# Summing the first batch's states on TensorE, ten of them weighed by GpSimd, with a shifted order of steps

## The chip, the cores and the metric

One core of a Trainium2 chip runs the whole program. The metric is the device time of one execution in microseconds (us); before the change the median of three runs is 1412.09 us. TensorE (PE) multiplies matrices into PSUM, VectorE (DVE) and ScalarE (ACT) work on SBUF and PSUM, GpSimd (POOL) on SBUF alone, and SyncE (SP) issues most of the DMAs. Each engine runs its own list of instructions in order; semaphores tie the lists together.

## What is computed

Eight batches of 750 x 256 inputs pass three layers. A token layer joins two rows, normalises them, multiplies by W and applies a relu: 375 rows of 256 per batch. A state-space layer follows, and then a mixture of eight experts with sigmoid gates above 0.5 (256 to 1024 to 256 each). The middle layer is where the change lies:

```
u = causal_conv(proj_u) + conv_b ;  delta = softplus(proj_delta)
for n in 32 states:                       # along 375 times, for 256 channels
    h_n = scan(h_n * exp(delta * A_n) + B_n * u)
y = u * D + sum_n C_n * h_n
out = y @ W_out.T ;   x = x + out
```

## The kernel before

The 256 channels lie as two halves (h = 0, 1) of 128 partitions, times along the free axis, so each step on a half is 128 x 375. For every state n VectorE multiplies the broadcast row B_n with u (`drive`, L1095), scans it against the decay (`scan`, L1101) in PSUM, and multiplies it by the row C_n into one of four slots of `hs` (`weigh`, L1111). ScalarE makes the decays, exp(delta * A_n), into three buffers (L761). GpSimd adds each weighed state to `y` (L1265). SyncE loads the rows B_n and C_n into two buffers each (`row`, L339); row n waits until the buffer's last user, state n-2, is done.

Around this runs the expert layer. A phase f has 64 steps (eight experts, eight parts each): TensorE makes Z (`first`, L554), ScalarE applies the relu twice, to full and to half precision (L780, L782), GpSimd takes their difference (`low`, L1277), and three steps later TensorE multiplies all that into O (`second`, L568). While phase f computes the experts of batch f, the middle layer of batch f+1 is done beside it (the mixer), and the token layer of batch f+2. An order written out by hand ties them: each piece has a step number (AT_..., X_..., H_... and others at the head of the file), `timeline` says which steps of which batch stand ahead of which expert step, and TensorE, ScalarE and GpSimd each walk through it. VectorE and SyncE have their own order by states (TOK_SUM, H_ROWS, GATE_ROWS and so on), tied to the others by semaphores. The mixer of the next batch runs six steps ahead of the experts (TURN = 70, a phase being 64).

The first batch has no experts beside it. Its 32 states run from about 42 us on; beside them the 16 weight tensors are prepared: ScalarE squares one with a sum (L810), TensorE adds the sum over the partitions (`total`, L537), ScalarE copies it out (L815), GpSimd raises it to a power for the scale (`weight_scale`, L1303), ScalarE scales to half precision (L822) and scales the raw copy (L830), and GpSimd subtracts the two in halves of 1024 columns (`weight_low`, L1315). For the four tensors in BY_VECTOR, VectorE does the last two at once (L1125). At the end of the states come the output products (AT_OUT, L470), the residual and its statistics (L1043 on VectorE), the transposition (AT_T2), and phase 0.

Of the kernel before, what the change touches and what calls it, by code (L numbers as in the profile page):

```python
# [89 lines left out]

def timeline(f, s, left):

    parts = [(f, s + TURN, False)] if s + TURN < POST else []
    if left:
        parts.append((f + 1, s + TURN - 64, left > 1))
    if left > 1 and s + TURN >= 128 - EARLY:
        parts.append((f + 2, s + TURN - 128, False))
    return parts


PARITY = {True: (0, 1, 0), False: (1, 0)}
# [7 lines left out]
BY_VECTOR = (2, 5, 8, 11)  # L109
# [10 lines left out]
def build(nc, x, x_t, tok_w, tok_b, chan, win, wout, bg, w1, w2, b2, out):  # L120
    with ExitStack() as ctx:
# [130 lines left out]

        totals = [O[:, 0, 0:1], O[:, 1, 0:1]]
        total_b = Z[:, 1, 0:E]
# [13 lines left out]
        def rows(tile):  # L268
# [12 lines left out]
            ab_done dve_passed pool_passed ones_ready gamma_done sp_first act_first delta_first""".split()  # L281
# [9 lines left out]
        def wait(eng, name, value):  # L291

            if not isinstance(value, int) or value > 0:
                eng.wait_ge(S[name], value)

# [12 lines left out]
        def _(sp):  # L308
# [81 lines left out]
        def _(pe):  # L390
# [70 lines left out]
            def behind(b, s):  # L461

                bank = C[:, :]
                for n, tiles in enumerate(((0, 1), (2,))):
                    if s == AT_OUT[n]:
                        if n == 0:
                            pe.wait_ge(S["y_added"], NS * (b + 1))
                        for j in tiles:
                            for k in range(DH):
                                last = mm(bank[0:P, (j % 2) * D:(j % 2) * D + D], y[:, k, j * P:(j + 1) * P],  # L470
                                          wout_s[:, k, :], start=(k == 0), stop=(k == DH - 1))
                        last.then_inc(S["out_psum"], 1)
                    if s == AT_B2[n]:
                        if n == 0:
                            pe.wait_ge(S["gwt_ready"], b + 1)
                        for j in tiles:
                            last = mm(bank[0:P, (j % 2) * D:(j % 2) * D + D], gwt[:, j * P:(j + 1) * P], b2_s[:, :],
                                      start=True, stop=True)
                        last.then_inc(S["b2_psum"], 1)
                for h in range(DH):  # L480
                    if s == AT_T2[h]:
                        pe.wait_ge(S["xhat2_ready"], b + 1)
                        transposes(bank, xh, h, 128).then_inc(S["xT2_psum"], 1)
# [33 lines left out]
            def chore(b, s):  # L517

                if s in BEHIND:
                    release()  # L520
                    behind(b, s)
                    held.append((behind_out, b, s))
# [63 lines left out]
            def phase(f, par, left, old):  # L586

                for s in range(STEPS):
                    for b, t, more in timeline(f, s, left):
# [34 lines left out]
            for t in range(-EARLY, TURN):  # L624
                chore(0, t)
                chore_ahead(1, t)
                for n in range(1, 2 * E):
                    if t == at_tensor(n) + TO_TOTAL:
                        total(n)
                if t == 2:  # L630
                    total_bias()
                if t == 10:
                    pe.wait_ge(S["bias_total"], 1)
# [12 lines left out]
        def _(act):  # L646
# [66 lines left out]
            def behind(b, s, par):  # L713
# [4 lines left out]
                if s == AT_OUT[1]:  # L718
                    act.wait_ge(S["out_psum"], 2 * b + 2)
                    fn(xh[:, 2, :], bank[0:P, 0:D], ACT.Copy).then_inc(S["out_ready"], 1)  # L720
                for h in range(DH):
                    if s == AT_T2[h]:
                        act.wait_ge(S["xT2_psum"], DH * b + h + 1)
                        fn(x2[par][0][:, h, :], bank[:, 0:T], ACT.Copy, scale=XS).then_inc(S["x2hi_ready"], 1)
# [143 lines left out]
            for t in range(-EARLY, TURN):  # L868
# [3 lines left out]
                if t >= 64 - EARLY:  # L872
# [6 lines left out]
                if t == 3:  # L879
# [6 lines left out]
            def phase(f, par, left, old):  # L886
                for s in range(STEPS):
                    for n, (b, t, more) in enumerate(timeline(f, s, left)):
                        mixer(b, t, more, PARITY[s + TURN < POST][n] ^ par)
# [12 lines left out]
        def _(dve):  # L902
# [117 lines left out]
            def boundary(b):  # L1020
# [6 lines left out]
                for k in range(KC):  # L1027
                    for h in range(DH):
# [8 lines left out]
                        tap.then_inc(S["tap_done"], 1)  # L1037

# [48 lines left out]
            def drive(b, n, h):  # L1087
# [5 lines left out]
                if n > 0 or not (isinstance(b, int) and b == 0):  # L1093
# [3 lines left out]
            def scan(b, n, h):  # L1097
# [6 lines left out]
            def weigh(b, n, h):  # L1104

# [14 lines left out]
            def weight_low(t):  # L1120
# [5 lines left out]
                                       op1=ALU.subtract).then_inc(S["wlo_vector"], 1)  # L1126

            def batch(b, par, more, after):
# [52 lines left out]
                weigh(b, NS - 1, 1)  # L1181
                if more:
                    boundary(b + 1)
# [47 lines left out]
        def _(pool):  # L1231
# [19 lines left out]

            def mixer(b, s, more, par):
# [5 lines left out]
                for n in range(NS):  # L1258
                    if s == at_add(n):
# [95 lines left out]
            for t in range(-EARLY, TURN):  # L1355
                mixer(0, t, True, 0)
                if t >= 64 - EARLY:
# [20 lines left out]
            def phase(f, par, left, old):  # L1378
                for s in range(STEPS):
                    for n, (b, t, more) in enumerate(timeline(f, s, left)):  # L1380
                        mixer(b, t, more, PARITY[s + TURN < POST][n] ^ par)
# [50 lines left out]
```

## Time and profile before

| | us |
|---|---|
| median of three runs (lowest, highest) | 1412.09 (1411.76, 1412.41) |
| the profiled execution | 1413.6 |
| its span, first to last instruction | 1411.8 |
| TensorE busy in the span | 1209.2 |
| VectorE, ScalarE, GpSimd busy | 1108.3, 1092.8, 1106.0 |
| mean granted clock of TensorE, share of 2.4 GHz | 0.925 |

A busy share over the whole span mixes stages with different limits. The rows further down are therefore cut by stage: busy time by engine in a stretch, waits with what ended them, and single instructions with their start, their length and, in brackets, the idle time before them and what ended it.

### The profile page before, as it was taken

How to read it: one execution, taken by the hardware profiler on the slowest of the kernel's cores; microseconds unless marked ns; L12 is line 12 of the kernel's file. 1: busy time of each engine (PE TensorE's matmuls, PEld its weight loads, DVE VectorE, ACT ScalarE, POOL GpSimd, SP SyncE). 2: the span in 40 equal slices, each digit the busy share in tenths (PEclk: the TensorE clock that was granted, in tenths of full speed). 3: DMA queues.
4: the chain of work that ended last, by engine and by line, in shares of the span. 5: the costliest groups of instructions: out<-in, count | busy, mean ns of one | idle time of the engine just before them, and what ended most of it. 6: DMA issues, size and time to landing. Idle time of an engine off the chain costs nothing.

```text
span 1411.8 us, 27299 instructions
## 1 busy us (share of the span) xinstructions
PE 1209.2 (86%) x8444; PEld 874.9 (62%) x8444; DVE 1108.3 (79%) x1996; ACT 1092.8 (77%) x2019; POOL 1106.0 (78%) x1072
## 2 busy tenths in 40 slices
PE   6113245999999999999999999999999999999997
PEld 4012123676767676667677776767676776777775
DVE  3889959898899889997989799988999899920000
ACT  2878655788878888788888887888878888966675
POOL 1587674898789878987889779987898889975554
PEclk8555556999999999999999999999999999999999
DMA  8384523434243424442543334342444244400000
GB/s 263 103 253 148 164 54 100 110 92 96 71 118 100 98 67 118 107 99 52 125 117 88 78 91 123 91 101 63 119 103 93 57 107 109 104 2 12 1 1 12
DMA packets 98998, 134.55 MB, mean 95 GB/s; under 512 B 9700, under 2 KB 96167, under 8 KB 98846
## 3 DMA queue, kind: packets, MB, share of 16 engines
q1 hardware_dynamic: 92286, 122.23, 34.4%
q10 hardware_dynamic: 6560, 10.49, 2.3%
q8 instruction: 71, 1.16, 0.3%
q14 instruction: 81, 0.66, 0.2%
HBM read 128.84 MB, written 3.84 MB: 94 GB/s over the span
## 4 chain that ended last, share of the span: by engine, by line
PE 37%; issue 21%; POOL 21%; ACT 5%; DVE 4%; DMA 1%; POOLq 1%; ACTq 0%; DVEq 0%
PE O L568 16%; PE Z L554 16%; POOL y L1265 8%; POOL fa L1277 7%; POOL fa L1288 4%; PE C L403 2%; DVE hs L1111 1%; ACT fa L782 1%; DVE V L1101 1%; ACT decay L761 1%; PE C L420 1%; PE C L470 1%; DMA brow<-bc_kept 1%; ACT fa L780 1%; POOL w_lo L1315 1%
## 5 line engine op out<-in xcount | busy, mean ns | idle before, releaser
L568 PE MATMUL O<-w_hi,fa 128*128 128x256 f16 x3072 | 577.7, 273 | 19.4 <-POOL fa L1277 19.3
L1277 POOL TENSOR_TENSOR fa<-fa 128x375 f16<-128x375 f32 x512 | 448.7, 888 | 141.8 <-ACT fa L782 140.4
L1101 DVE TENSOR_TENSOR_SCAN V<-decay,V 128x375 f32<-128x375 f32 x512 | 476.7, 931 | 42.5 <-ACT decay L761 42.3
L1265 POOL TENSOR_TENSOR y<-y,hs 128x750 f32<-128x750 f32 x256 | 422.2, 1649 | 102.6 <-DVE hs L1111 102.3
L780 ACT ACTIVATE fa<-Z,hb_s,zs 128x375 f32<-128x375 f32 x512 | 345.0, 674 | 126.5 <-PE Z L554 126.0
L568 PE MATMUL O<-w_lo,fa 128*128 128x256 f16 x1536 | 419.3, 273 | 0.0
L568 PEld LDWEIGHTS O<-w_hi,fa 128*128 128x128 f16 x3072 | 301.1, 98 | 93.5 <-POOL fa L1277 33.1
L782 ACT ACTIVATE fa<-Z,hb_s,zs 128x375 f16<-128x375 f32 x512 | 345.7, 675 | 2.2 <-PE O L568 2.2
L761 ACT ACTIVATE decay<-dl,chan_s 128x374 f32<-128x374 f32 x512 | 285.0, 616 | 10.8 <-DVE V L1101 10.3
L1095 DVE TENSOR_TENSOR V<-brow,V 128x375 f32<-128x375 f32 x512 | 268.9, 525 | 15.5 <-DMA brow<-bc_kept 15.1
L1111 DVE TENSOR_TENSOR hs<-crow,V 128x375 f32<-128x375 f32 x512 | 273.5, 534 | 3.8 <-DMA crow<-bc_kept 3.5
L554 PE MATMUL Z<-x2a,w_hi 128*128 128x375 f16 x1024 | 249.8, 327 | 9.3 <-ACT fa L782 8.8
L554 PE MATMUL Z<-fa,w_hi 128*128 128x375 f16 x1024 | 246.9, 324 | 6.4 <-ACT fa L782 3.3
L568 PEld LDWEIGHTS O<-w_lo,fa 128*128 128x128 f16 x1536 | 150.0, 98 | 37.3 <-issue 0.3
L554 PE MATMUL Z<-x2a,w_lo 128*128 128x375 f16 x512 | 167.0, 326 | 0.0
L554 PE MATMUL Z<-fa,w_lo 128*128 128x375 f16 x512 | 165.5, 323 | 0.0
L1288 POOL TENSOR_TENSOR fa<-fa 125x256 f32<-125x256 f32 x192 | 145.7, 787 | 2.3 <-ACT fa L791 2.3
L554 PEld LDWEIGHTS Z<-x2a,w_hi 128*128 128x128 f16 x1024 | 99.3, 99 | 63.8 <-ACT fa L782 14.2
L554 PEld LDWEIGHTS Z<-fa,w_hi 128*128 128x128 f16 x1024 | 98.8, 99 | 59.0 <-issue 9.5
L537 PE MATMUL O<-ssq,fa 128*128 128x1 f32 x32 | 9.0, 351 | 95.2 <-ACT w_hi L810 90.0
L791 ACT ACTIVATE fa<-O,gcur 125x256 f32<-125x256 f32 x192 | 77.4, 487 | 2.7 <-PE O L568 2.7
L537 PEld LDWEIGHTS O<-ssq,fa 128*128 128x128 f32 x32 | 7.8, 303 | 101.3 <-ACT w_hi L810 81.5
(161 smaller groups left out, 978.7 us busy)
## 6 DMA issues: line engine op xcount, KB each, us to landing
brow<-bc_kept SPq DMA_DIRECT2D x256, 187.5 KB, 3.1
crow<-bc_kept SPq DMA_DIRECT2D x256, 187.5 KB, 3.1
x_tok<-in_x SPq DMA_DIRECT2D x42, 125.0 KB
xu<-in_x_t SPq DMA_DIRECT2D x21, 250.0 KB, 3.5
fa<-in_w ACTq DMA_DIRECT2D x4, 1024.0 KB, 6.4
w_hi<-in_w ACTq DMA_DIRECT2D x3, 1024.0 KB, 7.3
w_lo<-in_w ACTq DMA_DIRECT2D x3, 1024.0 KB, 11.0
out<-fa SPq DMA_DIRECT2D x8, 375.0 KB
```

The lines of the kernel that those rows point to most:

```text
L554: last = mm(Z[:, s % ZR, 0:T], w1p[wp][:, e, k, j * 128:(j + 1) * 128], x2[par][xp][:, k, :], start=(n == 1), stop=(n == 3 * DH))
L568: last = mm(O[:, b, cols], hp[hq][:, s % HR, t * P:t * P + 128], w2p[wp][:, e, j, :], start=(j == 0 and n == 0 and t != 1), stop=(j == HJ ...
L761: fn(decay[:, n % DR, h, 1:T], dl[:, h, 1:T], ACT.Exp, scale=a_s[:, h, n:n + 1]).then_inc(S["decay_ready"], 1)
L780: fn(h32[:, s % HR, :], Z[:, s % ZR, 0:T], ACT.Relu, **args)
L782: fn(hp[0][:, s % HR, 0:T], Z[:, s % ZR, 0:T], ACT.Relu, **args).then_inc(S["relu_done"], 1)
L791: fn(tmp[:, t, :], O[0:P, b, cols], ACT.Copy, scale=gcur[:, t, e:e + 1]).then_inc(S["evac_done"], 1)
L1095: v.tensor_tensor(drv[:, h, :], brow[:, n % 2, :], u[:, h, :], ALU.mult).then_inc(S["driven"], 1)
L1101: v.tensor_tensor_scan(drv[:, h, :], decay[:, n % DR, h, :], drv[:, h, :], 0.0, ALU.mult, ALU.add).then_inc(S["scan_done"], 1)
L1111: v.tensor_tensor(hs[:, n % SL, h, :], crow[:, n % 2, :], drv[:, h, :], ALU.mult).then_inc(S["weighed"], 1)
L1265: g.tensor_tensor(y[:, :, :], y[:, :, :], hs[:, n % SL, :, :], ALU.add).then_inc(S["y_added"], 1)
L1277: g.tensor_tensor(hp[1][:, s % HR, 0:T], h32[:, s % HR, :], hp[0][:, s % HR, 0:T], ALU.subtract).then_inc(S["lo_done"], 1)
L1288: g.tensor_tensor(acc[:, t, :], acc[:, t, :], tmp[:, t, :], ALU.add).then_inc(S["acc_done"], 1)
```

## The change

For batch 0 alone the sum over the states moves to TensorE: `add_state` multiplies each weighed state by the identity and accumulates in the two banks of Z (`y_sum`), which the experts don't use yet. VectorE adds the total to y once (`first_whole`), inside the boundary to batch 1 after its first two taps, and the output products wait for that. Every third state from 2 to 29 (BY_POOL, ten states) is not weighed by VectorE: its scan writes into `hs`, and GpSimd multiplies it there by C_n (`first_weigh`). Loads of C's rows, the slots of `hs` and the drives wait accordingly. The second output group and the second transposition of batch 0 use a bank of their own (`second_bank`). Tensors 5 and 11 leave BY_VECTOR. The bias total moves from a bank of Z to O.

Many step numbers move, for all batches: the statistics of the tokens one step earlier on GpSimd (X_POWER 21 to 20), the first token product one later, also the third transposition, the projections, the softplus, the gate's exponential (two), the gates' rows and bias. And phase 0 begins with batch 1's mixer fewer steps ahead: `behind_first` starts four steps behind the old order and catches up by one step in every eight.

```diff
-AT_TOK, AT_T1 = (22, 27, 32), (33, 37, 42)
-AT_BC, AT_DELTA, AT_U = 44, (46, 47), (49, 51)
-AT_ABS, AT_EXP, AT_LN = 48, 49, 50
+AT_TOK, AT_T1 = (23, 27, 32), (33, 37, 43)
+AT_BC, AT_DELTA, AT_U = 45, (47, 48), (50, 52)
+AT_ABS, AT_EXP, AT_LN = 49, 50, 51
...
-AT_GEXP, AT_WT, AT_B2 = 70, 76, (78, 80)
-AT_GATES, AT_INIT = 76, 82
+AT_GEXP, AT_WT, AT_B2 = 72, 77, (79, 81)
+AT_GATES, AT_INIT = 77, 82
...
-X_HALVES, X_VAR, X_POWER = (1, 3, 5, 7, 9, 11), 12, 21
+X_HALVES, X_VAR, X_POWER = (1, 3, 5, 7, 9, 11), 12, 20
...
-X2_ROWS, X2_LOW, GATE_SUM, GATE_ROWS = 0, 3, 4, 6
+X2_ROWS, X2_LOW, GATE_SUM, GATE_ROWS = 0, 3, 4, 7
-FIRST_ROWS, FIRST_LOW, FIRST_GATE_SUM, FIRST_GATE_ROWS = 0, 1, 3, 4
+FIRST_ROWS, FIRST_LOW, FIRST_GATE_SUM, FIRST_GATE_ROWS = 0, 1, 2, 4
...
+LATE = 4
+def behind_first(s):
+    return s + TURN - 64 - max(LATE - s // 8, 0)
...
-    parts = [(f, s + TURN, False)] if s + TURN < POST else []
-    if left:
-        parts.append((f + 1, s + TURN - 64, left > 1))
+    parts = [(0, f, s + TURN, False)] if s + TURN < POST else []
+    if isinstance(f, int) and f == 0:
+        parts += [(1, 1, t, True) for t in range(behind_first(s - 1) + 1, behind_first(s) + 1)]
+    elif left:
+        parts.append((1, f + 1, s + TURN - 64, left > 1))
...
-BY_VECTOR = (2, 5, 8, 11)
+BY_VECTOR = (2, 8)
+BY_POOL = tuple(range(2, NS - 2, 3))
...
+        def second_bank(b, n):
+            return Z[:, 0, :] if n == 1 and isinstance(b, int) and b == 0 else C[:, :]
...
-        total_b = Z[:, 1, 0:E]
+        total_b = O[:, 1, 8:8 + E]
+        y_sum = Z[:, :, 0:T]
...
-                if n >= 2 or not (isinstance(b, int) and b == 0):
+                if g and isinstance(b, int) and b == 0:
+                    if n >= 2:
+                        wait_weighed(sp, n - 2)
+                elif n >= 2 or not (isinstance(b, int) and b == 0):
                     sp.wait_ge(S["weighed" if g else "driven"], 2 * (NS * b + n - 1))
...
+            def add_state(n):
+                wait_weighed(pe, n)
+                for h in range(DH):
+                    last = mm(y_sum[:, h, :], ident[:, :], hs[:, n % SL, h, :], start=(n == 0), stop=(n == NS - 1))
+                last.then_inc(S["y_added"], 1)
...
             for t in range(-EARLY, TURN):
+                for n in range(NS):
+                    if t == at_add(n):
+                        add_state(n)
                 chore(0, t)
...
-                v.tensor_tensor_scan(drv[:, h, :], decay[:, n % DR, h, :], drv[:, h, :], 0.0, ALU.mult,
+                kept = drv[:, h, :]
+                if isinstance(b, int) and b == 0 and n in BY_POOL:
+                    if n >= SL:
+                        dve.wait_ge(S["y_added"], n - SL + 1)
+                    kept = hs[:, n % SL, h, :]
+                v.tensor_tensor_scan(kept, decay[:, n % DR, h, :], drv[:, h, :], 0.0, ALU.mult,
...
+            def first_whole():
+                dve.wait_ge(S["y_start"], 1)
+                dve.wait_ge(S["y_added"], NS)
+                v.tensor_tensor(y[:, :, :], y[:, :, :], y_sum, ALU.add).then_inc(S["y_whole"], 1)
...
+            def first_weigh(n):
+                pool.wait_ge(S["scan_done"], 2 * (n + 1))
+                pool.wait_ge(row_in[1][n % 2], 16 * (n // 2 + 1))
+                g.tensor_tensor(hs[:, n % SL, :, :], hs[:, n % SL, :, :],
+                                crow[:, n % 2, :].unsqueeze(1).broadcast_to([128, DH, T]),
+                                ALU.mult).then_inc(S["pool_weighed"], 1)
...
+                    if s == at_add(n) - 1 and isinstance(b, int) and b == 0 and n in BY_POOL:
+                        first_weigh(n)
-                    if s == at_add(n):
+                    if s == at_add(n) and not (isinstance(b, int) and b == 0):
```

## Rows read from the trace of the kernel before

**Rows 1.** Stages: stretch, length; busy of five engines, granted clock, DMA share, GB/s.

```profile
42.00:199.30 157.30, 36.02 (x82) 21.38 (x82) 137.00 (x227) 119.96 (x148) 116.27 (x74) 0.50 0.54 157
199.30:210.80 11.50, 5.82 (x12) 3.63 (x12) 5.12 (x10) 1.11 (x3) 7.77 (x14) 0.50 0.08 23
210.80:359.50 148.70, 128.94 (x861) 91.19 (x862) 134.25 (x249) 111.26 (x215) 113.53 (x107) 0.91 0.40 95
359.50:510.20 150.70, 145.39 (x1051) 105.80 (x1049) 137.78 (x248) 124.73 (x243) 129.51 (x127) 1.00 0.39 97
```

**Rows 2.** Waits, 42 to 199.3 us: waiting line, releaser: us in total, times, longest.

```profile
DVE V L1101 <- ACT decay L761: 9.0, 4, 4.9
...
ACT w_hi L822 <- POOL s_w L1303: 14.9, 8, 3.8
```

**Rows 3.** Groups by line, 42 to 199.3 us: busy us, mean ns, idle before.

```profile
L1125 DVE SCALAR_TENSOR_TENSOR w_lo<-fa,s_w,w_hi 128x2048 f16<-128x2048 f32 x2 | 6.1, 3048 | 0.0
...
L1265 POOL TENSOR_TENSOR y<-y,hs 128x750 f32<-128x750 f32 x31 | 51.1, 1649 | 31.9 <-DVE hs L1111 31.6
...
L1315 POOL TENSOR_TENSOR w_lo<-w_lo,w_hi 128x1024 f16<-128x1024 f32 x10 | 21.5, 2154 | 1.8 <-ACT w_lo L830 1.8
...
L830 ACT ACTIVATE fa<-fa,s_w 128x2048 f32<-128x2048 f32 x4 | 8.0, 1992 | 0.0
```

**Rows 4.** Timeline of VectorE, states of batch 0: start us, length us, instruction.

```profile
73.21 0.93 DVE L1101 TENSOR_TENSOR_SCAN V<-decay,V 128x375 f32<-128x375 f32 x1
74.05 0.52 DVE L1095 TENSOR_TENSOR V<-brow,V 128x375 f32<-128x375 f32 x1
74.49 0.53 DVE L1111 TENSOR_TENSOR hs<-crow,V 128x375 f32<-128x375 f32 x1
74.94 0.41 DVE L921 BATCH_NORM_STATS2 stx<-x_tok 125x6 f32<-125x256 f32 x1
...
197.78 0.93 DVE L1101 TENSOR_TENSOR_SCAN V<-decay,V 128x375 f32<-128x375 f32 x1
198.75 0.55 DVE L1111 TENSOR_TENSOR hs<-crow,V 128x375 f32<-128x375 f32 x1
```

**Rows 5.** Timeline of TensorE: a projection and the output products of batch 0.

```profile
175.95 2.87 PE L420 MATMUL C<-xT,win_s 128*128 128x375 f32 x4 [2.27 <-ACT xT L682]
...
203.75 3.75 PE L470 MATMUL C<-wout_s,y 128*125 128x256 f32 x8 [13.74 <-POOL y L1265]
```

**Rows 6.** DMA issues of the page: count, KB each, median us to landing.

```profile
crow<-bc_kept SPq DMA_DIRECT2D x256, 187.5 KB, 3.1
```

**Rows 7.** Timeline of VectorE: the residuals of batches 0, 1 and 2.

```profile
210.78 0.96 DVE L1043 TENSOR_TENSOR h<-h,xh 125x768 f32<-125x768 f32 x1 [6.38 <-ACT xh L720]
...
359.48 0.96 DVE L1043 TENSOR_TENSOR h<-h,xh 125x768 f32<-125x768 f32 x1 [5.20 <-ACT xh L720]
...
510.22 0.96 DVE L1043 TENSOR_TENSOR h<-h,xh 125x768 f32<-125x768 f32 x1 [5.14 <-ACT xh L720]
```

**Rows 8.** Timeline of GpSimd and TensorE where the experts of phase 0 start.

```profile
227.80 1.77 POOL L1265 TENSOR_TENSOR y<-y,hs 128x750 f32<-128x750 f32 x1 [1.95 <-DVE hs L1111]
...
236.18 1.77 POOL L1265 TENSOR_TENSOR y<-y,hs 128x750 f32<-128x750 f32 x1 [2.83 <-DVE hs L1111]
...
238.96 0.27 PE L568 MATMUL O<-w_hi,fa 128*128 128x256 f16 x1 [1.33 <-POOL fa L1277]
```

**Rows 9.** Timeline, stalls in phases 0 and 1, on three engines.

```profile
276.08 0.94 DVE L1101 TENSOR_TENSOR_SCAN V<-decay,V 128x375 f32<-128x375 f32 x1 [3.73 <-ACT decay L761]
...
423.80 0.87 POOL L1242 TENSOR_TENSOR xrs<-xve,nhalf 125x3 f32<-125x3 f32 x1
...
426.34 0.49 PE L554 MATMUL Z<-fa,w_hi 128*128 128x375 f16 x2 [1.07 <-ACT fa L782]
...
465.72 0.40 PE L413 MATMUL C<-ident,sp_s 125*128 125x125 f32 x2 [0.89 <-DVE sp_s L965]
```

**Rows 10.** Waits of VectorE from 376 to 517 us.

```profile
DVE V L1101 <- ACT decay L761: 4.0, 4, 2.5
```

More of the change, by code:

```diff
@@ L87, in at_add, with done_by @@
     return at_state(n) + (3 if n < 3 else 1 if n >= NS - 3 else 2)
+LATE = 4
+def behind_first(s):
+    return s + TURN - 64 - max(LATE - s // 8, 0)
 def timeline(f, s, left):
-    parts = [(f, s + TURN, False)] if s + TURN < POST else []
-    if left:
-        parts.append((f + 1, s + TURN - 64, left > 1))
+    parts = [(0, f, s + TURN, False)] if s + TURN < POST else []
[3 more added lines that the diff above has]
+        parts.append((1, f + 1, s + TURN - 64, left > 1))
     if left > 1 and s + TURN >= 128 - EARLY:
-        parts.append((f + 2, s + TURN - 128, False))
+        parts.append((2, f + 2, s + TURN - 128, False))
     return parts
-PARITY = {True: (0, 1, 0), False: (1, 0)}
 def at_tensor(t):
     return 0 if t == 1 else 1 + (t - 2) * 50 // (2 * E - 2)
-BY_VECTOR = (2, 5, 8, 11)
+BY_VECTOR = (2, 8)
+BY_POOL = tuple(range(2, NS - 2, 3))
+def done_by(n, pool):
+    return sum((k in BY_POOL) == pool for k in range(n + 1))
 AT_LOAD = {6: 9, 7: 9, 8: 10, 9: 13, 10: 17, 11: 21, 12: 31, 13: 35, 14: 38, 15: 42}
@@ L294, in wait, with wait_weighed @@
                 eng.wait_ge(S[name], value)
+        def wait_weighed(eng, n):
+            if n in BY_POOL:
+                eng.wait_ge(S["pool_weighed"], done_by(n, True))
+            else:
+                eng.wait_ge(S["weighed"], 2 * done_by(n, False))
         consts = [(chan_s, chan),
@@ L465, in behind @@
                     if s == AT_OUT[n]:
+                        bank = second_bank(b, n)
                         if n == 0:
                             pe.wait_ge(S["y_added"], NS * (b + 1))
+                            if isinstance(b, int) and b == 0:
+                                pe.wait_ge(S["y_whole"], 1)
                         for j in tiles:
@@ L482, in behind @@
                         pe.wait_ge(S["xhat2_ready"], b + 1)
-                        transposes(bank, xh, h, 128).then_inc(S["xT2_psum"], 1)
+                        transposes(second_bank(b, h), xh, h, 128).then_inc(S["xT2_psum"], 1)
                 if s == AT_GATE:
@@ L521, in chore @@
                     behind(b, s)
-                    held.append((behind_out, b, s))
+                    if not (isinstance(b, int) and b == 0 and s in (AT_OUT[0], AT_T2[0])):
+                        held.append((behind_out, b, s))
             def chore_ahead(b, s):
@@ L588, in phase @@
                 for s in range(STEPS):
-                    for b, t, more in timeline(f, s, left):
+                    for _, b, t, more in timeline(f, s, left):
                         chore(b, t)
@@ L629, in _ @@
                         total(n)
-                if t == 2:
+                if t == 3:
+                    pe.wait_ge(S["total_ready"], 2)
                     total_bias()
-                if t == 10:
+                if t == 5:
                     pe.wait_ge(S["bias_total"], 1)
@@ L719, in behind @@
                     act.wait_ge(S["out_psum"], 2 * b + 2)
-                    fn(xh[:, 2, :], bank[0:P, 0:D], ACT.Copy).then_inc(S["out_ready"], 1)
+                    fn(xh[:, 2, :], second_bank(b, 1)[0:P, 0:D], ACT.Copy).then_inc(S["out_ready"], 1)
                 for h in range(DH):
@@ L723, in behind @@
                         act.wait_ge(S["xT2_psum"], DH * b + h + 1)
+                        bank = second_bank(b, h)
                         fn(x2[par][0][:, h, :], bank[:, 0:T], ACT.Copy, scale=XS).then_inc(S["x2hi_ready"], 1)
@@ L887, in phase @@
                 for s in range(STEPS):
-                    for n, (b, t, more) in enumerate(timeline(f, s, left)):
-                        mixer(b, t, more, PARITY[s + TURN < POST][n] ^ par)
+                    for ahead_by, b, t, more in timeline(f, s, left):
+                        mixer(b, t, more, (ahead_by % 2) ^ par)
                     experts(f, s, old)
@@ L1037, in boundary @@
                         tap.then_inc(S["tap_done"], 1)
+                        if k == 0 and h == 1 and isinstance(b, int) and b == 1:
+                            first_whole()
             def residual(b, par):
@@ L1092, in drive @@
                     dve.wait_ge(S["tap_done"], KC * DH * b + DH * (KC - 1) + h + 1)
-                if n > 0 or not (isinstance(b, int) and b == 0):
+                if isinstance(b, int) and b == 0:
+                    if n - 1 in BY_POOL:
+                        dve.wait_ge(S["scan_done"], 2 * (n - 1) + h + 1)
+                    elif n > 0:
+                        dve.wait_ge(S["weighed"], 2 * done_by(n - 1, False) - 1 + h)
+                else:
                     dve.wait_ge(S["weighed"], 2 * (NS * b + n - 1) + h + 1)
@@ L1100, in scan @@
                 dve.wait_ge(S["decay_ready"], 2 * (NS * b + n) + h + 1)
-                v.tensor_tensor_scan(drv[:, h, :], decay[:, n % DR, h, :], drv[:, h, :], 0.0, ALU.mult,
+                kept = drv[:, h, :]
[4 more added lines that the diff above has]
+                v.tensor_tensor_scan(kept, decay[:, n % DR, h, :], drv[:, h, :], 0.0, ALU.mult,
                                      ALU.add).then_inc(S["scan_done"], 1)
             def weigh(b, n, h):
+                if isinstance(b, int) and b == 0 and n in BY_POOL:
+                    return
                 if h == 0:
@@ L1181, in batch @@
                 weigh(b, NS - 1, 1)
+                if isinstance(b, int) and b == 0:
+                    dve.wait_ge(S["weighed"], 2 * done_by(NS - 1, False))
+                    dve.sem_inc(S["weighed"], 2 * len(BY_POOL))
                 if more:
@@ L1379, in phase @@
                 for s in range(STEPS):
-                    for n, (b, t, more) in enumerate(timeline(f, s, left)):
-                        mixer(b, t, more, PARITY[s + TURN < POST][n] ^ par)
+                    for ahead_by, b, t, more in timeline(f, s, left):
+                        mixer(b, t, more, (ahead_by % 2) ^ par)
                     experts(f, s, old)
```

8 lines of the change are left out of this document (4 added, 4 removed).

## The prediction

> **What bounds the kernel now.** I read the profile in the order of its stages. Cut at the landmarks of VectorE's stream [rows 1], the time has four parts: the lead up to 42 us, the 32 states of batch 0, a short hand-over, and then the expert phases. The stages ask for different things. From 210.8 on TensorE is busy nearly all the time (145.39 of 150.7 us in the fourth row), so a phase costs what TensorE costs plus its few stalls. In the 157.3 us of batch 0's states TensorE does 36 us of work at the lower clock (granted 0.50, 1.2 GHz), and nobody is full: VectorE leads with 137.0 us, ScalarE and GpSimd follow with 120 and 116. So here it is VectorE plus what it waits for, 157.3 - 137.0 = 20.3 us. The waits by releaser show 9.0 of these as waits for ScalarE's decays, and behind them a ring: ScalarE waits 14.9 us for the weight scales that GpSimd computes [rows 2], and GpSimd, whose additions stand between those scales, follows VectorE's products in program order (an addition of batch 1 shows the same wait, 2.83 [rows 8]). Whatever starts the expert phase earlier moves the whole rest, since seven further phases follow at TensorE's pace.
>
> **The change, part by part.** I make the sum against the profiled execution, 1413.6 us (span 1411.8 and 1.8 around it); it lies 1.5 above the median of the runs, 1412.1, so the same gain is then taken from the median.
>
> *A: the states of batch 0.* Off VectorE go two low parts of weights (tensors 5 and 11, both from the raw buffer in fa), 6.1 us together [rows 3]. Ten states lose their two weighings. A weighing takes 0.45 from its start to the next instruction's [rows 4], so 10 x 2 x 0.45 = 9.0. But it stood between two instructions that depend on each other; without it they follow directly. The last scan of the batch and its weighing show such a pair: the second starts 0.97 after the first, 0.04 after its end, where a free successor starts some 0.08 before the end [rows 4]. That is 0.12, twice in each of ten states: 2.4 given back. Net 6.1 + 9.0 - 2.4 = 12.7, and VectorE has 124.3 left. That a scan writes SBUF and not PSUM no row shows; the weighing, which writes SBUF from PSUM, is as long at its 0.45 pitch as the drive, so I take nothing, bounded by 0.05 either way on 20 scans, 1 us.
>
> ScalarE gets two copies more, 2 x 1.99 [rows 3], and so 124 too. GpSimd loses 32 additions of 1.65 (53 us), and gets ten weighings, whose nearest row is the addition over the same 750 columns (16.5 us), and four half low parts of 2.15 (8.6): 28 less [rows 3]. Its stream no longer stands behind VectorE at every state, so the 14.9 us of ScalarE's waits for scales should mostly go. In exchange TensorE takes the additions: per state two products with 375 moving columns, which is what one four-record projection shows: 2.87 at 1.2 GHz [rows 5], half at 2.4 GHz. At the low clock 32 x 2.87 = 92 and with the 36 of before 128 of some 146: covered, but no longer by much. New on TensorE's queue, behind each addition's wait, are the 15 column sums of the weight scales and the token products of batch 1; ScalarE waits for those sums. New on the sync queue: the load of C's row n+2 waits for GpSimd's weighing of state n, and the next B row is queued behind it. Between the end of scan n and the weighing of n+2 VectorE has about 5.3 us of other work (one and a half states of two scans, drives and weighings at pitches of 0.84, 0.44 and 0.45 [rows 4]); the path through GpSimd, 1.65, and a row's load, 3.1 [rows 6], is 4.8: covered while GpSimd is free, uncovered by up to a half low part, 2.15, where it is not.
> With VectorE and ScalarE both at 124 the waits will not vanish. I let them grow from 20.3 to 22: a gain of **11**. Bounds: 21.7, if the 9.0 for decays go as well, and a loss of 9, if all ten rows come a half low part late (12.7 - 21.5).
>
> The row for elementwise work says that GpSimd needs 1.65 for what costs VectorE 0.90. The Trainium skill (GPSIMD Engine Reference, Engine selection) says to leave elementwise work on VectorE, as GpSimd is about twice as slow on two inputs; the ratio here, 1.8, agrees, and by that rule the ten weighings are not worth moving. What it would make of the time is the second rival.
>
> *B: from the last weighing to the residual.* Before: from 199.3 to 210.78, 11.5 us [rows 4, 7]. There the last addition stood behind a low part on GpSimd; the output products then took 3.75 and, after ScalarE had emptied the bank, about half of that again [rows 5]. After: addition on TensorE, 3.0; the whole sum is put together on VectorE inside the boundary (768 columns take 0.96 in the residual's row [rows 7]), 1.0; then 3.75 + 1.9 with no wait for the bank, since the second group has its own, and 0.5 for the copy: 10.2. At 2.4 GHz it is VectorE's dl and two taps, 2.0, then 1.0, 2.0, 1.0, 0.5: 6.6. So 1.3 to 4.9; the stage is at 0.50 now, while the additions make TensorE busier just ahead of it. I take **2.5**.
>
> *C: the experts of phase 0 start earlier against batch 1.* Now the first output product, at 238.96, follows GpSimd's fifth addition of batch 1, at 236.18; in the new order it follows the third, at 227.80 [rows 8]: 8.4 us earlier. The gate's exponential on ScalarE moves two steps later, out of the way of the first relu. But the mixer then has 36 steps to do in 32 steps of experts, and VectorE goes through batch 1 at its own pace, so most of the lead is given back unless VectorE's own stalls shrink. One does: at 276.08 VectorE waited 3.73 for a decay that ScalarE had behind a wait [rows 9]. With the experts ahead and the token statistics earlier, that goes; I add a little for the rest: **4.5**, bounds 0 and 8.4.
>
> *D: the shifted steps, in all phases.* From residual to residual a phase takes 510.22 - 359.48 = 150.74 [rows 7]. In it TensorE stalls 1.07 at 426.34 for a relu that stood behind the token rows, which waited for GpSimd's rstd at 423.80; the change computes that one step earlier and uses it one step later. It stalls 0.89 at 465.72 for the normalised rows of tile 2; that transposition moves a step later. VectorE waits 4.0 us per phase for decays, so its ring can follow [rows 9, 10]. Both together are 1.96; I take 1.7 in each of the five full phases 1 to 5: **8.5**, bounds 0 and 15 (3 per phase). What else moves by a step or two (gate rows, output bias, projections, softplus) I cost at nothing: each is read at least a step, some 2.3 us (150.7 / 64), after it is made; if that cover fails, a stall of the size of those above comes back, which is the lower bound of D.
>
> Sum: 11 + 2.5 + 4.5 + 8.5 = 26.5. The profiled execution would come to 1387, the runs to 1412.1 - 26.5 = **1385.6**.
>
> **Rivals.**
> - *The shifts give nothing.* TensorE and VectorE both close the phase (TensorE 145.4 of 150.7), and a stall taken away may come back as the next. Then D = 0 and C = 2: 1412.1 - 15.5 = 1396.6. For it: VectorE waits 5.14 at each residual, which no shift touches [rows 7].
> - *GpSimd weighs too late.* If it is usually inside a low part when a scan ends, rows land late and VectorE waits at some seven of ten states, 7 x 2.15 = 15: 1400. For it: half of GpSimd's time in that stage stays busy; against it: 28 us less work.
> - *Slower: the sums behind the additions.* If ScalarE's three decay buffers don't reach over addition plus column sum, ScalarE stands about one state of 4.9 us (157.3 / 32) at each of 15 column sums: 124 + 74 = 198 us for the stage, 41 more than before, less B, C and D: 1412 + 41 - 15.5 = 1437. It decides from the point where an addition ends over two states behind its scan. Against it: before, the sums wait for nothing but ScalarE.
> - *More than that.* The waits for decays go (21.7), TensorE is at 2.4 GHz at the hand-over (4.9), C 5, D 12: 1368.
>
> **Chances.** Forecast 0.45; no gain by shifts 0.20; late weighing 0.15; slower 0.07; more 0.13. The range takes in all but the slower case and its neighbourhood: 1366 to 1405. A difference of 0.2% (2.8 us) is about what a measurement can tell from no change. Slower holds 0.07, the same 0.05 (a late weighing together with idle shifts), faster 0.88.
>
> **What would show it.** A: the last weighing of batch 0 near 188, VectorE's busy time there near 124, decay waits near 9, GpSimd's waits for VectorE mostly gone; a C row among the longest waits would be the second rival, a ScalarE wait for the column sums the third. B: last weighing to residual near 9. C: first output product about 20 after the residual, no 3.73 stall. D: 149 from residual to residual, no stall of TensorE at the token rows or at the third transposition. Phases still at 150.7 would refute D; a stage of over 157 would refute A.

## The result and the profile after

The changed kernel takes 1408.97 us (median of 20 runs, 1406.68 to 1414.10) against 1412.53 of the kernel before beside it: a ratio of 0.9978 [0.9970, 0.9985], 0.2% faster where 1.9% was forecast. Its profiled execution has a span of 1407.4 us, 4.4 less than before. Cut by VectorE's residuals (start of the first in us, then from one to the next), the spans stand so:

| kernel | batch 0 | phase 0 | 1 | 2 | 3 | 4 | 5 |
|---|---|---|---|---|---|---|---|
| before | 210.78 | 148.70 | 150.74 | 150.65 | 151.69 | 150.77 | 150.67 |
| after | 211.29 | 146.69 | 150.71 | 150.83 | 148.50 | 150.96 | 150.51 |

So the hand-over to the experts comes no earlier (+0.5), phase 0 is 2.0 shorter, phase 3 is 3.2 shorter, and the other phases are as they were. The stages of the kernel after (stretch, length; busy of PE, PEld, DVE, ACT, POOL; granted clock, DMA share, GB/s) answer to [rows 1]:

```profile
42.00:202.60 160.60, 93.01 (x207) 50.91 (x207) 121.02 (x204) 124.67 (x150) 89.11 (x58) 0.67 0.53 152
202.60:211.30 8.70, 6.98 (x16) 4.24 (x16) 6.19 (x11) 1.09 (x3) 4.42 (x12) 0.61 0.33 66
211.30:358.00 146.70, 126.89 (x861) 90.49 (x862) 138.51 (x249) 110.70 (x215) 113.52 (x107) 0.94 0.38 96
358.00:508.70 150.70, 144.88 (x1051) 106.15 (x1049) 140.38 (x249) 124.75 (x243) 129.76 (x127) 1.00 0.38 97
```

In batch 0's states the work of three engines is near what the prediction made it (VectorE 121 for a forecast 124, ScalarE 125 for 124, GpSimd 89 for 88). TensorE is busy 93 us and not 128, as its granted clock was 0.67 in this stretch (one matmul of a projection took 0.64 on average for 0.87 before) and the prediction had reckoned with the 0.50 of before. And yet the stage is 3.3 longer: VectorE's waits went from 20.3 to 39.6. In a phase VectorE is busy 2.6 more than before with the same instructions. These are the two things to explain.

The waits of the first stage after (42 to 202.6 us: us in total, times, longest) answer to [rows 2]:

```profile
DVE V L1161 <- ACT decay L809: 12.8, 6, 5.5
DVE hs L1161 <- issue: 11.4, 4, 4.2
...
ACT ssr L863 <- PE O L573: 12.1, 7, 2.9
ACT h L702 <- PE C L435: 5.1, 3, 2.9
ACT up L722 <- PE C L452: 3.8, 1, 3.8
ACT xT L707 <- PE C L445: 3.6, 2, 2.6
ACT w_hi L870 <- POOL s_w L1385: 3.4, 3, 1.8
...
PE Z L584 <- DVE hs L1174: 37.1, 14, 10.3
PE Z L584 <- POOL hs L1328: 25.4, 8, 8.0
```

ScalarE no longer waits for GpSimd's scales (14.9 before, 3.4 now). It waits for TensorE instead, 25.5 us (4.4 before) with the 0.9 of a second projection: column sums, token products, projections and transpositions, which wait in TensorE's order behind additions (L584) of states that aren't there yet. The scans into hs marked "issue" are not a matter of slots at one place at least: the scan at 154.85 starts 0.1 after the end of the decay that it reads. ScalarE began that decay only at 154.16, after a copy that waited for TensorE's transposition until 152.0 and a weight scaling of 1.99.

From the last weighing to the residual, on VectorE and TensorE (start, length, instruction, idle before), to be read against [rows 4, 5, 7]:

```profile
201.90 0.55 DVE L1174 TENSOR_TENSOR hs<-crow,V 128x375 f32<-128x375 f32 x1
...
205.43 0.94 DVE L1195 TENSOR_TENSOR y<-y,Z 128x750 f32<-128x750 f32 x1 [0.60 <-PE Z L584]
...
211.29 0.96 DVE L1093 TENSOR_TENSOR h<-h,xh 125x768 f32<-125x768 f32 x1 [1.83 <-ACT xh L767]
```

```profile
202.50 2.82 PE L584 MATMUL Z<-hs,ident 128*128 128x375 f32 x4 [5.06 <-DVEq L1253]
206.51 3.40 PE L505 MATMUL C<-wout_s,y 128*125 128x256 f32 x8 [1.19 <-DVE y L1195]
209.74 1.03 PE L505 MATMUL Z<-wout_s,y 128*125 128x256 f32 x4
```

That is 8.8 us (202.45 to 211.29) where it was 11.5.

In phase 1 TensorE's two stalls of [rows 9], 1.07 and 0.89, are gone. What stands in their place, by the waits from 358 to 508.7 us and by VectorE's groups of instructions there (count, busy us, mean ns, idle before):

```profile
PE O L611 <- POOL fa L1359: 5.7, 7, 1.2
...
POOL y L1347 <- DVE hs L1174: 12.4, 15, 2.3
```

```profile
L985 DVE TENSOR_TENSOR h<-h,tokb_r 125x256 f32<-125x256 f32 x3 | 5.3, 1782 | 0.0
L990 DVE TENSOR_SCALAR h<-h 125x256 f32<-125x256 f32 x3 | 2.8, 936 | 0.0
```

The same two views of the kernel before, from 359.5 to 510.2 us:

```profile
PE O L568 <- POOL fa L1277: 3.1, 4, 1.0
...
POOL y L1265 <- DVE hs L1111: 9.6, 10, 2.2
```

```profile
L937 DVE TENSOR_TENSOR h<-h,tokb_r 125x256 f32<-125x256 f32 x3 | 2.1, 701 | 0.0
...
L942 DVE TENSOR_SCALAR h<-h 125x256 f32<-125x256 f32 x3 | 1.7, 567 | 0.0
```

TensorE waits for low parts 2.6 longer, VectorE's token sums (L985) take 3.2 longer and the relus behind them (L990) 1.1. One of the sums takes 3.75 us for what takes 0.42 elsewhere. Beside it, GpSimd's stream (timeline of VectorE, then of GpSimd):

```profile
426.56 3.75 DVE L985 TENSOR_TENSOR h<-h,tokb_r 125x256 f32<-125x256 f32 x1
```

```profile
425.77 1.73 POOL L1359 TENSOR_TENSOR fa<-fa 128x375 f16<-128x375 f32 x2
427.44 1.79 POOL L1347 TENSOR_TENSOR y<-y,hs 128x750 f32<-128x750 f32 x1
429.17 0.86 POOL L1359 TENSOR_TENSOR fa<-fa 128x375 f16<-128x375 f32 x1
430.49 0.91 POOL L1359 TENSOR_TENSOR fa<-fa 128x375 f16<-128x375 f32 x1 [0.46 <-ACT fa L830]
```

GpSimd runs without a pause up to 430.03; the sum ends at 430.31. In the kernel before, the same sum fell into a pause of GpSimd, which waited 0.59 for a relu of ScalarE (VectorE, then GpSimd):

```profile
428.17 0.42 DVE L937 TENSOR_TENSOR h<-h,tokb_r 125x256 f32<-125x256 f32 x1
```

```profile
426.95 0.91 POOL L1277 TENSOR_TENSOR fa<-fa 128x375 f16<-128x375 f32 x1
428.46 0.85 POOL L1277 TENSOR_TENSOR fa<-fa 128x375 f16<-128x375 f32 x1 [0.59 <-ACT fa L782]
```

In phase 0 after, the same sum takes 5.42, from 276.04 to 281.46, and GpSimd runs without a pause from before it up to 281.17. In phase 3 it is not held up (three sums in 2.2 us), and that is the phase of 148.50.

### The profile page after: what moved, and what is told of

Its sections match the earlier page's. It is cut to its first block and busy times, and to the rows that moved or that the text cites. A ratio compares the mean times of both kernels' runs of the same rounds, so it can differ in the third digit from the quotient of the medians.

```text
span 1407.4 us, 27487 instructions
## 1 busy us (share of the span) xinstructions
PE 1260.6 (90%) x8572; PEld 906.1 (64%) x8572; DVE 1109.6 (79%) x1975; ACT 1096.8 (78%) x2021; POOL 1076.2 (76%) x1054
## 5 line engine op out<-in xcount | busy, mean ns | idle before, releaser
L1161 DVE TENSOR_TENSOR_SCAN V<-decay,V 128x375 f32<-128x375 f32 x492 | 457.7, 930 | 32.5 <-ACT decay L809 32.0
L1347 POOL TENSOR_TENSOR y<-y,hs 128x750 f32<-128x750 f32 x224 | 369.7, 1650 | 86.9 <-DVE hs L1174 86.9
L1174 DVE TENSOR_TENSOR hs<-crow,V 128x375 f32<-128x375 f32 x492 | 262.5, 534 | 2.0 <-DMA crow<-bc_kept 1.5
L584 PE MATMUL Z<-hs,ident 128*128 128x375 f32 x128 | 76.4, 740 | 67.7 <-DVE hs L1174 37.1
L584 PEld LDWEIGHTS Z<-hs,ident 128*128 128x128 f32 x128 | 32.3, 277 | 95.9 <-DVE hs L1174 34.0
```

What stands on the lines that cost most here:

```text
L584: last = mm(y_sum[:, h, :], ident[:, :], hs[:, n % SL, h, :], start=(n == 0), stop=(n == NS - 1))
L1161: v.tensor_tensor_scan(kept, decay[:, n % DR, h, :], drv[:, h, :], 0.0, ALU.mult, ALU.add).then_inc(S["scan_done"], 1)
L1174: v.tensor_tensor(hs[:, n % SL, h, :], crow[:, n % 2, :], drv[:, h, :], ALU.mult).then_inc(S["weighed"], 1)
L1347: g.tensor_tensor(y[:, :, :], y[:, :, :], hs[:, n % SL, :, :], ALU.add).then_inc(S["y_added"], 1)
```

## The experiments

Times and ratios are against the kernel before, run beside each. The first residual and the phases come from VectorE's timeline, as in the table above; they belong to one profiled execution, which lies up to 3.6 us off the median:

| run | us | ratio | batch 0 | phase 0 | phases 1, 2 |
|---|---|---|---|---|---|
| shifts_only | 1403.07 | 0.9938 [0.9924, 0.9953] | 206.50 | 145.79 | 150.56, 150.67 |
| sums_only | 1425.70 | 1.0089 [1.0075, 1.0102] | 220.44 | 148.67 | 150.58, 150.65 |
| vector_weighs | 1412.00 | 0.9994 [0.9983, 1.0004] | 213.51 | 143.60 | 150.62, 150.83 |
| late_sums | 1393.50 | 0.9864 [0.9850, 0.9878] | 197.94 | 143.02 | 150.86, 151.02 |
| late_sums_vector | 1390.63 | 0.9849 [0.9836, 0.9863] | 196.17 | 143.06 | 150.73, 150.37 |
| late_sums_old_lead | 1395.53 | 0.9881 [0.9865, 0.9896] | 195.64 | 145.77 | 150.81, 151.10 |
| tok_pool | 1416.45 | 1.0028 [1.0019, 1.0038] | 212.25 | 143.62 | 151.60, 151.71 |
| pool_yields | 1399.43 | 0.9904 [0.9888, 0.9921] | 196.22 | 145.42 | 151.88, 151.60 |
| late_adds | 1400.88 | 0.9915 [0.9901, 0.9928] | 197.88 | 146.65 | 151.10, 149.07 |
| late_psum_tokens | 1383.89 | 0.9796 [0.9780, 0.9812] | 198.62 | 143.02 | 149.28, 149.07 |
| late_vector_psum | 1383.46 | 0.9788 [0.9775, 0.9801] | 196.05 | 143.00 | 148.85, 149.34 |
| late_vector_psum_adds | 1395.70 | 0.9868 [0.9845, 0.9890] | 196.45 | 141.80 | 148.73, 151.09 |

### The two halves of the change

**shifts_only**, made from the kernel before:

```diff
-AT_TOK, AT_T1 = (22, 27, 32), (33, 37, 42)
+AT_TOK, AT_T1 = (23, 27, 32), (33, 37, 43)
...
-X_HALVES, X_VAR, X_POWER = (1, 3, 5, 7, 9, 11), 12, 21
+X_HALVES, X_VAR, X_POWER = (1, 3, 5, 7, 9, 11), 12, 20
```

> The kernel before with the moved step numbers alone (AT_TOK, AT_T1, AT_BC to AT_LN, AT_GEXP, AT_WT, AT_B2, AT_GATES, X_POWER, GATE_ROWS): no sums on TensorE, no later start of batch 1's mixer. Theory P: the stalls of TensorE at the token rows and the third transposition go, the token sum on VectorE grows to 3 or 4 us, phases stay at 150.7, time 1412 within 2. The prediction's step D: phases at 149, time 1404.

**sums_only**, made from the kernel after:

```diff
-AT_TOK, AT_T1 = (23, 27, 32), (33, 37, 43)
+AT_TOK, AT_T1 = (22, 27, 32), (33, 37, 42)
...
-LATE = 4
+LATE = -1
```

> The changed kernel with the step numbers and the order of batch 1's mixer put back: sums on TensorE, GpSimd's weighings and the second bank alone. If the parts add up (the steps alone gave -9.8 us, the whole change -3.6): about +6, 1419 us, residual of batch 0 near 215.5 us against 210.8 before. The prediction's A and B: -13.5, 1399, residual near 197. If the steps helped only because no addition stood ahead of the token products: the sums alone near 1410.

The shifts alone are worth 9.8 us, close to step D's 8.5, but they come from elsewhere: the first residual comes 4.3 earlier, phase 0 is 2.9 and phase 3 is 3.1 shorter, and phases 1, 2, 4 and 5 move by 0.1 on average. (In batch 0's states VectorE's waits for decays come to 5.9 for 9.0 before; what shortens them is not shown.) The time is the one of step D by coincidence; the phases are those of theory P (with VectorE busy 140.3 us in phase 1 for 137.8 before). The sums alone cost 12.7, with the first residual 9.7 later, which none of the three expectations had: there ScalarE's waits for TensorE come to 31.2. The halves don't add up (2.9 slower in sum, 3.6 faster together); that the shifts also place the token products among the additions may be why, but no run separates it.

### Batch 0's states: order, or who weighs

**late_sums**, from the kernel after, on TensorE:

```diff
-                    if t == at_add(n):
+                    if t == at_add(n) + 2:
                         add_state(n)
```

> The changed kernel with TensorE's additions of the states put two steps (about one state) later in its order, behind the chores and column sums of those steps. Theory L (ScalarE waited 25 us for column sums, token products and transpositions that were queued on TensorE behind additions waiting for fresh states; its decays came late, VectorE waited): ScalarE's waits for TensorE fall to 12 or less, the stage of batch 0's states from 160.6 to about 150, time 1399. Rival G (GpSimd weighs late; the slots of hs come free late whatever the order on TensorE): stage at 160 or more, time 1409 to 1415.

**vector_weighs**, from the kernel after, and **late_sums_vector**, from late_sums:

```diff
-BY_POOL = tuple(range(2, NS - 2, 3))
+BY_POOL = ()
...
-                    dve.sem_inc(S["weighed"], 2 * len(BY_POOL))
```

> The changed kernel with no state weighed by GpSimd: VectorE weighs all 32, the sums stay on TensorE. VectorE's busy time in the stage rises from 121 to about 128. Rival G (GpSimd's late weighings are what held TensorE and VectorE): stage about 150, time 1399. Theory L (additions ahead of ScalarE's answers, whoever weighs): the stage stays at 158 to 163, time 1407 to 1412.

> The later additions (late_sums) with no state weighed by GpSimd. The prediction's price for the ten weighings on VectorE: 9.0 of work less 2.4 of dependent starts, so the stage grows by 4 to 7 us and the time from 1393.5 to about 1399. Rival (GpSimd's weighing is worth nothing, as VectorE waits for ScalarE's decays anyway): 1393.5 within 1.5.

The order decides. With the additions two steps later, the same instructions take 147.4 us for the stage instead of 160.6 (stage and waits of late_sums, 42 to 189.4 us):

```profile
42.00:189.40 147.40, 92.58 (x209) 50.12 (x210) 122.62 (x206) 123.67 (x151) 90.46 (x60) 0.70 0.56 166
```

```profile
DVE V L1161 <- ACT decay L809: 6.0, 3, 2.3
DVE hs L1161 <- issue: 4.0, 1, 4.0
...
ACT w_hi L870 <- POOL s_w L1385: 10.0, 5, 3.5
...
ACT xT L707 <- PE C L445: 2.0, 2, 1.5
ACT xu L722 <- PE C L452: 1.9, 1, 1.9
```

ScalarE's waits for TensorE fell from 25.5 to 3.9, the column sums' among them to nothing that the view lists; VectorE's waits at scans fell from 24.2 to 10.0. Theory L holds, and the gain (15.5 us on the median) is larger than it said. Who weighs matters little: without GpSimd's weighings the kernel takes 3 us more with the additions where the change has them (rival G wanted 10 less), and with the additions later it is not slower (1390.6 for 1393.5, intervals that overlap), though VectorE is busy 7 us more (129.6 in its stage of 146.0). Rival G falls, and so does the prediction's price for the weighings.

### The later start of batch 1's mixer

**late_sums_old_lead**, from late_sums:

```diff
-LATE = 4
+LATE = -1
```

> The later additions (late_sums) with batch 1's mixer put back to six steps ahead from the first step of phase 0 on. The prediction's step C (the later start is worth 4.5 us of phase 0, 0 to 8.4): residual to residual of phase 0 from 143.0 to about 147.5, time 1398. Rival (the start is given back within the phase, the steps alone had brought it to 145.8): 143 to 144.5, time within 1.5 of 1393.5.

Phase 0 grows by 2.75, but the first residual comes 2.30 earlier; the second residual moves by 0.45 (340.96 to 341.41). The later start is given back within the two stages, as the rival said, though at another place (why the first residual moves is not shown); the medians differ by 2.0 with overlapping intervals.

### The phases: what VectorE's token instructions wait for

**tok_pool**, from the kernel after (the call in VectorE's order is taken out):

```diff
+                    if more and s == AT_TOK[j] + 1:
+                        token_sum(b + 1, 1 - par, j)
...
+            def token_sum(b, par, j):
...
+                pool.wait_ge(S["tok_out"], NT * b + j + 1)
+                g.tensor_tensor(h0[par][:, j, :], h0[par][:, j, :], tokb_r[:, :], ALU.add).then_inc(S["tok_summed"], 1)
```

> The changed kernel with one edit for batches 1 to 7: the sum h + tokb (125x256, both operands in SBUF) goes from VectorE to GpSimd. Theory P (this instruction, which took 3.75 us in phases 1 and 2 against 0.42 where GpSimd paused, waits for a gap in GpSimd's stream, and so gave back what the shifted steps saved): phases 1, 2, 4 and 5 fall from 150.7 to about 147.5, phase 0 by up to 5, the time from 1409 to about 1391. Rival Q (the phase is closed by TensorE and by VectorE's ring in any case, the long instruction only fills slack): phases stay at 150.7 and the time at 1409, or above it by GpSimd's 3 x 0.7 us.

The phases became longer by 0.9. The sum was gone from VectorE, but the next instruction there, the relu, 0.28 us long where nothing holds it up, took its place (VectorE, then GpSimd):

```profile
425.82 3.51 DVE L990 TENSOR_SCALAR h<-h 125x256 f32<-125x256 f32 x1 [1.12 <-POOL h L1359]
```

```profile
425.74 1.78 POOL L1347 TENSOR_TENSOR y<-y,hs 128x750 f32<-128x750 f32 x1
427.47 1.71 POOL L1364 TENSOR_TENSOR fa<-fa 128x375 f16<-128x375 f32 x2
431.14 1.52 POOL L1347 TENSOR_TENSOR y<-y,hs 128x750 f32<-128x750 f32 x1 [1.96 <-DVE hs L1174]
```

It ends at 429.33, GpSimd's string of work at 429.18. This run leaves open what the held-up sum costs a phase, but it shows that the sum itself isn't the cause. **pool_yields**, from late_sums, makes GpSimd pause:

```diff
                     if s == at_add(n) and not (isinstance(b, int) and b == 0):
+                        for j in range(NT):
+                            if more and n == TOK_SUM[j] - 1:
+                                pool.wait_ge(S["h0n_ready"], NT * (b + 1) + j + 1)
```

> The later sums (late_sums, 1393.5) with waits added and nothing taken away: in batches 1 to 6 GpSimd, before it adds the state ahead of each token sum (states 14, 16 and 19), waits until VectorE's sum and relu of that tile are done. Its stream pauses there by force. Theory P (VectorE's instruction with both operands in SBUF starts only in a pause of GpSimd): the sum takes under 0.6 us and the relu under 0.5 in every phase (before: 3.75 and 0.9), VectorE's busy time falls from 140.4 to about 136, and phases come to 149 to 151, as the pause itself costs GpSimd's low parts something; time 1383 to 1394. Rival (the long instruction has another cause, as ScalarE's rows arriving late): sum and relu stay as long, the pauses come on top, phases at 152 or more, time above 1400.

```profile
410.37 1.21 DVE L985 TENSOR_TENSOR h<-h,tokb_r 125x256 f32<-125x256 f32 x1
411.95 0.28 DVE L990 TENSOR_SCALAR h<-h 125x256 f32<-125x256 f32 x1
```

```profile
409.59 1.70 POOL L1362 TENSOR_TENSOR fa<-fa 128x375 f16<-128x375 f32 x2
412.46 1.78 POOL L1350 TENSOR_TENSOR y<-y,hs 128x750 f32<-128x750 f32 x1 [1.16 <-DVE h L990]
```

A wait added on GpSimd makes VectorE's instruction shorter: GpSimd stops at 411.29, the sum ends at 411.58, and the relu takes its 0.28; the other two sums of the phase took 0.79 and 0.41, the other relus 0.36 and 0.28. So the cause of the long sums is GpSimd's unbroken stream. Theory P missed on the sizes: the first two sums stayed above 0.6, VectorE's busy time came to 138.8 and not 136. The price went elsewhere: VectorE's normalisation of tile 2 now took 3.46, TensorE waited 6.9 for low parts, and the phases came to 151.5 to 151.9, above what theory P allowed and near its rival.

**late_psum_tokens**, from late_sums, takes the operands out of SBUF. The token steps move with it (AT_TOK 23, 27, 34; AT_T1 32, 37, 44; the third tile's states by one), and ScalarE's copy of the rows goes:

```diff
+                    v.scalar_tensor_tensor(out=C[0:P, 0:D], in0=C[0:P, 0:D], scalar=xrs[:, j:j + 1], in1=tokb_r[:, :],
+                                           op0=ALU.mult, op1=ALU.add).then_inc(S["tok_summed"], 1)
...
+                    source = C[0:P, 0:D]
```

> The later additions with the token layer's scale, sum and relu of batches 1 to 7 done by VectorE in PSUM: one instruction C * xrs + tokb in place in C, and the relu from C into h; ScalarE's copy of the token rows goes, the third token product and the transpositions move by a step or two, the third tile's statistics by one state. No VectorE instruction of the two has more than one operand in SBUF. Theory P (sum or relu, whichever comes first, waits for a gap of GpSimd, 5 us a phase in all with both operands in SBUF, and this closes the phase): sum and relu take under 0.6 us each, VectorE's busy time in a phase falls from 140.4 to about 135, phases from 150.8 to about 147, time near 1377. Rival Q (TensorE and its relu ring close the phase): VectorE's busy time falls as well, but phases stay at 150 to 151, time 1390 to 1394.

```profile
L986 DVE SCALAR_TENSOR_TENSOR C<-C,xrs,tokb_r 125x256 f32<-125x256 f32 x3 | 1.4, 482 | 0.0
...
L1000 DVE TENSOR_SCALAR h<-C 125x256 f32<-125x256 f32 x3 | 1.2, 412 | 0.0
```

Sum and relu are never held up now, though GpSimd's stream is as unbroken beside them (VectorE, then GpSimd):

```profile
410.29 0.48 DVE L986 SCALAR_TENSOR_TENSOR C<-C,xrs,tokb_r 125x256 f32<-125x256 f32 x1
```

```profile
409.50 1.73 POOL L1369 TENSOR_TENSOR fa<-fa 128x375 f16<-128x375 f32 x2
411.17 1.80 POOL L1357 TENSOR_TENSOR y<-y,hs 128x750 f32<-128x750 f32 x1
```

VectorE's busy time in a phase falls by 3.9 (140.4 to 136.5), and the phases by 1.6. That is half-way: 9.6 us on the median, but phases at 149.2 and not at 147; waits for decays rose from 2.7 to 4.4. The edit also takes three copies a phase off ScalarE and moves token steps, so the 1.6 is the worth of all this together. **late_adds**, from late_sums, goes the other way and takes GpSimd's waits for VectorE out:

```diff
-                    if s == at_add(n) and not (isinstance(b, int) and b == 0):
+                    if s == at_add(n) + (n < NS - 3) and not (isinstance(b, int) and b == 0):
```

> The later sums (late_sums, 1393.5) with one more edit: in the phases GpSimd adds state n to y one step later in its order (the last three states as they were), behind the low part of that step. Theory R (in a phase TensorE waits 5.7 us for low parts that stand on GpSimd behind an addition waiting for VectorE's fresh state, 12.4 us of such waits; so each delay of VectorE comes back as a stall of TensorE, wherever the token steps stand): GpSimd's waits for VectorE fall below 5, TensorE's waits for low parts to 2 or 3, phases from 150.8 to about 148, time near 1379. Rival Q (VectorE's own ring of 140.4 busy and 10 of waits closes the phase): TensorE's waits move to another place, phases within 0.7 of 150.8, time 1390 to 1396.

```profile
PE C L427 <- DVE ssr L1128: 2.6, 1, 2.6
PE O L611 <- POOL fa L1359: 1.8, 4, 1.0
...
POOL y L1347 <- DVE hs L1174: 7.1, 8, 1.9
```

```profile
380.48 3.20 DVE L1125 TENSOR_SCALAR ssq<-ssq 125x24 f32<-125x24 f32 x1
```

TensorE's waits for low parts fell as theory R said, from 5.7 to 1.8. But a GpSimd that waits less pauses less: a VectorE instruction on 24 columns took 3.20 us (GpSimd ran without a pause up to 383.64), VectorE's busy time rose to 142.3 in phase 1, and TensorE waited 2.6 for the gates behind it. Phases lie between 149.1 and 152.2, and the time is 7.4 above late_sums. In the profiled executions, 3.6 us apart, the loss stands in phase 0 (146.65 for 143.02, VectorE busy 140.1 for 134.8). Here the phases do not follow the first token sum: phase 2 takes 149.07 with a sum of 3.74, phase 5 takes 152.23 with one of 0.42. Theory R is right on the wait and wrong on the gain.

### Together

**late_vector_psum** joins late_sums_vector and late_psum_tokens; **late_vector_psum_adds** adds the edit of late_adds.

> Later sums, all states weighed by VectorE, token sum and relu in PSUM: the edits of late_sums_vector and late_psum_tokens together. If they add up: 1390.6 + 1383.9 - 1393.5 = 1381.

> The same with GpSimd's additions one step later in the phases. Theory R: phases from 149.2 to about 147, time near 1370. Rival Q: phases at 149, 1381.

The first is the fastest kernel tried, 2.1% below the kernel before and 1.8% below the changed one (1383.46 to 1408.97); against late_psum_tokens it is no different, and it lies 2.5 above the 1381 at which the two gains would add up. The later additions on GpSimd spoil it again by 12 us (1395.70), which neither theory R (1370) nor its rival (1381) expected.

## Why the prediction was wrong, step by step

In all, 26.5 us were predicted and the stages of the profiled execution give 4.3: 14.3 are missing in A, 2.5 in C and 5.5 in D.

- **A, 11 us predicted, -3.3 measured.** The work on VectorE, ScalarE and GpSimd came out within 3.3 us; the failing step is "I let them grow from 20.3 to 22". The waits doubled to 39.6, because additions that wait for fresh states stand in TensorE's order ahead of ScalarE's sums and token products; with the additions two steps later (late_sums) they are 24.8. That is the rival that got a chance of 0.07: its mechanism was the one at work, its size was not (25.5 us of ScalarE's waits in place of 74, spread over column sums and token work). The 9.0 of weighings, the largest term of the gain, was not on the path: with the additions out of the way it brings nothing (1393.5 with GpSimd's weighings, 1390.6 without). The rival of GpSimd weighing too late is not what happened, as vector_weighs shows. The Trainium skill (GPSIMD Engine Reference, Engine selection) advises against such a move of elementwise work, and late_sums_vector agrees with that outcome.
- **B, 2.5 predicted, 2.6 measured.** Its terms held: the sum inside the boundary 0.94, the second output group without a wait, 1.03. That 2.5 of the range from 1.3 to 4.9 came so near is partly luck: it was chosen and not worked out, and the granted clock, 0.61 here, fell between its two cases (whose shorter one adds up to 6.5, not 6.6).
- **C, 4.5 predicted, 2.0 measured.** The stall of 3.73 is gone (VectorE's waits for decays in phase 0 fell from 7.4 to 2.4), and the first output product comes 21.1 after the residual, both as forecast. The term that failed is "I add a little for the rest": a token sum held up for 5.0 us more than its 0.42 gave back what the stall had cost. Where it isn't held up (late_sums), phase 0 is 143.0, 5.7 below before. The later start itself moved the second residual by 0.45.
- **D, 8.5 predicted, 3.0 measured, and nothing of it in phases 1, 2, 4 and 5.** Both stalls of TensorE went, as the prediction wanted it, and by its own condition (phases at 150.7) the step is refuted. The step that failed is "VectorE waits 4.0 us per phase for decays, so its ring can follow": its waits for decays and for GpSimd's rstd did fall, by 1.3 and 1.5, but its instructions with all their operands in SBUF grew by about as much, as GpSimd's stream had lost a pause beside them. Phase 3 is the exception in the changed kernel and in shifts_only, 3.2 and 3.1 shorter: there the first sum takes 0.41 and 0.51. In late_sums it takes 3.76 in phase 3 as well, and that phase 150.59. The rival "the shifts give nothing" had this part right for the changed kernel. It had said that a stall taken away may come back as the next, but not that it would come back inside VectorE's busy time; its C = 2 agrees by chance.

What stays open: what closes a phase at 149 once sum and relu are free, and why phases of late_adds differ by 3 us without regard to the sums. Moving VectorE's 3.9 us out brought 1.6; the other instructions of this kind (normalisation, gates, softplus sum) were not taken out of SBUF, so it wasn't tried whether the rest lies there.

## What to carry to other kernels

An operation moved to an idle engine brings its wait along: look at what stands behind it in that engine's order and who waits for that, and place it late enough that its wait holds up nothing that another engine needs (two steps were worth 15 us here). A stall that is removed on one engine may have been the pause that another needed; so compare the length of single instructions of one shape across a trace, since time held up shows as busy time. Before pricing work taken off an engine, see whether that engine's waits would simply grow by as much.

## What the runs showed of the hardware that was not expected

VectorE instructions with their operands in SBUF (two inputs, or a tensor-scalar from SBUF to SBUF) were held up where GpSimd ran without a gap, at the longest ones not by one GpSimd instruction but by a whole string of them: 0.42 us of work took 3.75 and 5.42, and 125x24 elements took 3.20 (0.12 elsewhere in late_adds), each ending 0.04 to 0.29 us after GpSimd's last instruction. It is not always the whole string: in phase 1 of the changed kernel the relu at 439.26 took 1.42 and ended at 440.68, where one GpSimd instruction ended (440.53) and the next followed without a gap. What decides between the two no run shows. The sum and the relu with the matrix in PSUM took 0.48 and 0.41 in every phase, most of them in the middle of such strings.

The Trainium skill (SBUF — State Buffer, SBUF: two separate sides) tells of an exclusive lock on a port pair that VectorE and GpSimd share, for VectorE's instructions with two SBUF inputs or in a two-port mode. The traces agree with that; beyond it, the 3.75 and 5.42 above show that VectorE's instruction can stay out over several GpSimd instructions in a row.
